# A causal attention whose scores stay unmasked: GpSimd sets the exponentials of later keys to zero, with new orders at four stages' ends and constants built earlier

## The chip, the cores and the metric

One Trainium2 chip, all 8 cores. Every core runs the same program on two of the 16 batches of 128 tokens; the cores do not talk to each other. The metric is device microseconds of the slowest core, the median of several runs. Engines are called PE (TensorE), DVE (VectorE), ACT (ScalarE), POOL (GpSimd) and SP (SyncE, which issues the DMAs). SBUF is the on-chip memory, PSUM the memory that PE writes its products into (8 banks of 128 x 512 f32).

## The reference

Eight sublayers, each added to its input: four attentions against a fixed context of 128 x 64 (A0 to A3) and four feed-forward networks (F0 to F3).

```python
x = x + xattn0(layernorm(x), ctx)      # A0: 16 heads of 16 over 4 key groups, then a product with Wc
x = x + moe0(layernorm(x))             # F0: shared part and 8 experts of 176, weights of the best 2
x = x + xattn1(layernorm(x), ctx)      # A1: 32 heads of 8
x = x + moe1(layernorm(x))             # F1: shared part and 32 experts of 128, best 8
x = x + xattn2(layernorm(x), ctx)      # A2: the causal one, below
x = x + ffn2(layernorm(x))             # F2: ternary weights, RMS norm of the hidden values
x = x + xattn1(layernorm(x), ctx)      # A3: as A1
x = x + moe3(layernorm(x))             # F3: as F0, sigmoid scores

def xattn2(q, latent):                 # 16 heads of 16
    qh, (kh, vh) = heads(q @ Wq.T), heads(latent @ Wkv_expand.T)
    scores = qh @ kh.T / 4
    scores = where(tril, scores, finfo.min)   # a query sees keys up to its own place
    return concat(softmax(scores) @ vh) @ Wout.T
```

Every expert is computed for every token and multiplied by the token's weight for it (zero for those not chosen).

## The kernel before

The program is written engine by engine, with semaphores by hand; each engine runs its own list in order, and waits stand in that list. The stages are A0, F0, A1, F1, A2, F2, A3, F3, one after the other; every product on PE is in f32 or in its rounded form f32r, and the important ones are made of a high and a low part.

**Attention.** Queries are handled in four units of 128 columns of the model (`n`). For each unit PE turns the queries (stage T), computes scores for the row maxima (F; DVE reduces them in `attention`, the L1086 rows), turns the queries with the maxima in them (R), computes the scores with keys on the partitions (S, `scores`, into bank 2 or 3), ACT takes the exponential into EX (four buffers), and PE multiplies it with the values (P, `values`, L1393). After that ACT copies the result (OT), PE turns it back (O, L1428) and DVE divides by the sum. `order` and `ORDER` write out the order: P of one half unit stands right behind S of the next, and in the first half of the stage F, T and R of later units stand between them. In A2 the keys are those of the model's own heads (`own_kv`), eight half units in all, and a mask is laid under the scores with a product of its own: `IDENTR` with MQ ahead of F (L1363) and `IDENTR` with MK ahead of S (L1378). `causal_mask` makes both masks on POOL in F0 (the i of `HOUSE_AT` and the next, L472 to L474), `rounded_mask` rounds them on ACT (L692, at the i of `MASKS_AT`).

**What else runs in A2.** The ternary weights of F2 are made in 12 chunks; two fall into A2. Of each chunk's steps, POOL does the subtraction Qd and the addition Qr there (L574, L577) and DVE the rest (L1051 Qs, L1058, L1064, L1068); in F0 and F1 DVE does them all.

**Feed-forward.** `experts` walks over blocks of 128 hidden units. For each, PE does gate and up products (L1475, L1477), ACT the silu (L795), DVE the product of both into AV (`mul`, L1123), in F0 and F3 also the token's weight (`weigh`, L1130), and two blocks later PE the down product (L1516, L1518). The second half of `gate_up(i)` waits for `mul(i - 2)`. In F1 each down product goes to a bank of its own, and DVE adds it to X with the token's weight (`add`, L1155), one block behind the down product; `down(i)` waits for `add(i - 2)`. The last blocks have code of their own: `last_downs` (L1542, L1549) goes over the three last blocks for token tile 0, signals `half` so that DVE can finish that tile, and then over the same blocks for tile 1.

**Weights.** SP loads a block (WS), ACT rounds it (`split_high`, WH, L664), POOL subtracts to get the low part (`split_low`, WL, L543, two instructions of 128 x 256).

**Constants.** `whose_units` makes SEL8, the matrix that spreads an expert's weight over its hidden units, with small fills and selections and one wide copy (L553 to L561); `group_ones` makes GROUP for the ternary sums (L590 to L593). Before, POOL makes them between the `split_low` calls at F0's start.

Of F2, ACT makes square and high part of each block (`hidden_high`, L801, L803), DVE the low part (`low`, L1136), and `squares` on PE sums the squares (L1525, L1528) for the norm that `finish` needs. Where PE has to wait for long, `keep_clock` gives it products without use (L1279).

Of the kernel before, what the change touches and what calls it, by code (L numbers as in the profile page):

```python
# [15 lines left out]
F32R = mybir.dt.float32r  # L16
# [5 lines left out]
P = 128  # L22
NT = 2
T = NT * P
D = 256
# [173 lines left out]
def weighed(f):  # L199
# [16 lines left out]
MASKS_AT = (10, 12)  # L216
# [28 lines left out]
def build(nc, x, ctx, lw, bias_c, bias_r, bias_g, wb, qw, out):  # L245
    stack = ExitStack()
    with stack:
# [20 lines left out]
        MK = sb("MK", [P, 4 * P], F32R)  # L268
# [184 lines left out]
        def _(pool):  # L453
# [14 lines left out]
            def causal_mask(n):  # L468

                held, of_query, of_key = ((KK, 1, -1), (AO, -1, 1))[n]  # L470
                masks = held[:].rearrange("p t d -> p (t d)")
# [3 lines left out]
                                        pattern=[[0, 4], [of_key, P]], channel_multiplier=of_query).then_inc(S.mask, 1)  # L475
# [27 lines left out]
            def housekeeping(i):  # L503

                if i == HOUSE_AT:
                    pool.wait_ge(S.o, UNITS)
                    pool.wait_ge(S.gate, 1)
                    causal_mask(0)
                if i == HOUSE_AT + 1:
                    causal_mask(1)  # L510
# [58 lines left out]
            def quant(stage, c):  # L569

                k = c % 2
                if stage == "Qd":
                    pool.wait_ge(S.q_s, c + 1)
                    nc.gpsimd.tensor_tensor(QD[:, k], QS[:, k], QU[:, k], ALU.subtract).then_inc(S.q_d, 1)  # L574
                if stage == "Qr":
                    pool.wait_ge(S.q_d, c + 1)
                    nc.gpsimd.tensor_tensor(QS[:, k], QU[:, k], QD[:, k], ALU.add).then_inc(S.q_r, 1)  # L577
# [34 lines left out]
            values("A0")  # L612
            for idx in range(SPLIT_IN_A0):
                split_low(idx)
# [12 lines left out]
            group_ones()  # L627
            split_low(SPLIT_IN_A0 + 1)
            whose_units()
# [29 lines left out]
        def _(act):  # L659
# [30 lines left out]
            def rounded_mask(n):  # L690
                act.wait_ge(S.mask, 2)
                nc.scalar.copy((MQ, MK)[n][:], (KK, AO)[n][:].rearrange("p t d -> p (t d)")).then_inc(S.mask, 1)  # L692

# [96 lines left out]
            def experts(f):  # L790
# [6 lines left out]
                def hidden_high(i):  # L797
# [4 lines left out]
                    ge(act, S.dn, n - 2)  # L802
                    nc.scalar.copy(AH[:, n % 3], AV[:, n % HELD]).then_inc(S.ah, 1)  # L803
# [6 lines left out]
                for i in range(f.n):  # L810
# [14 lines left out]
                    if f is F0 and i in MASKS_AT:  # L825
# [865 lines left out]
```

## Time and profile before

| | us |
|---|---|
| median of 3 runs | 316.68 (315.62 to 317.95) |
| the profiled execution's own time | 315.59 |
| its span, first to last instruction | 313.9 |

The span is that of the slowest core; the others lie between 313.1 and 313.9. Times within the rows are microseconds from the span's start. The chain of waits goes back from the last instruction to whatever released it, and so shows which work sets the end. The timeline lists each engine's instructions, with the idle time before one in brackets and the engine that ended it. Matmul ends are modelled, and a matmul that starts behind an idle time shows a longer duration.

Stages by time: A0 7 to 27, F0 28 to 72, A1 73 to 103, F1 104 to 191, A2 193 to 220, F2 223 to 240, A3 242 to 271, F3 271 to 311.

### The profile page before, as it was taken

What the parts mean: (1) busy time and instruction counts of PE and PEld (TensorE: products, weight loads), DVE (VectorE), ACT (ScalarE), POOL (GpSimd) and SP (SyncE); (2) the same over time, 40 slices, a digit from 0 to 9 for tenths busy, and PEclk for the clock granted to TensorE, in tenths of its full rate; (3) what the DMA queues carried; (4) which work ended last, traced back from release to release, by engine and by line L of the source; (5) the groups of instructions that cost most, each with busy time, mean ns of one, the idle gap of its engine ahead of it and who ended that gap; (6) DMA issues with size and microseconds to landing.
All of it is one profiled execution on the core that took longest, in us unless ns stands there. A gap on an engine that the chain in (4) does not pass through costs nothing.

```text
span 313.9 us, 6213 instructions; the slowest of 8 cores (313.1 to 313.9 us)
## 1 busy us (share of the span) xinstructions
PE 294.1 (94%) x2102; PEld 242.1 (77%) x2102; DVE 203.9 (65%) x527; ACT 158.9 (51%) x338; POOL 129.6 (41%) x218
## 2 busy tenths in 40 slices
PE   6798989999999999999999998999999999999996
PEld 4656988886555799999999986777798555699994
DVE  4645765798943476989989876564576865444232
ACT  3694553762686534566664433566274477343410
POOL 5094985892130016877756562050102221003600
PEclk9999999999999899999999999999999999999999
DMA  6564362865031006677778883000000031003200
GB/s 149 186 142 146 103 158 67 219 180 133 0 102 33 1 19 163 177 200 198 191 173 212 200 205 82 2 2 0 0 3 1 2 100 36 0 5 99 69 0 33
DMA packets 21038, 29.76 MB, mean 95 GB/s; under 512 B 2832, under 2 KB 11408, under 8 KB 20880
## 3 DMA queue, kind: packets, MB, share of 16 engines
q1 hardware_dynamic: 21008, 29.37, 36.4%
q8 instruction: 17, 0.28, 0.4%
q14 instruction: 13, 0.11, 0.1%
HBM read 29.10 MB, written 0.26 MB: 94 GB/s over the span
## 4 chain that ended last, share of the span: by engine, by line
PE 78%; DVE 8%; ACT 6%; issue 5%; DMA 1%; POOL 1%; SPq 0%; DVEq 0%; ACTq 0%; POOLq 0%
PE B L1475 18%; PE B L1516 9%; PE B L1477 9%; PE B L1518 5%; PE B L1279 5%; PE B L1393 4%; PE B L1376 4%; PE B L1367 4%; PE B L1354 3%; PE B L1428 2%; PE B L1472 2%; DVE QX L1086 2%; PE B L1335 1%; DMA X<-x 1%; PE B L1492 1%
## 5 line engine op out<-in xcount | busy, mean ns | idle before, releaser
L543 POOL TENSOR_TENSOR WL<-WS,WH 128x256 fp32r<-128x256 f32 x124 | 89.1, 743 | 87.2 <-ACT WH L664 86.5
L1475 PE MATMUL B<-XT,WH 128*128 128x256 f32 x496 | 110.6, 303 | 1.3 <-DVE AV L1123 1.3
L1475 PEld LDWEIGHTS B<-XT,WH 128*128 128x128 f32 x496 | 82.8, 191 | 3.3 <-DVE AV L1123 1.5
L795 ACT ACTIVATE SIL<-B 128x256 f32<-128x256 f32 x70 | 27.0, 385 | 76.6 <-PE B L1475 73.1
L1477 PE MATMUL B<-XT,WL 128*128 128x256 f32 x248 | 65.2, 284 | 0.0
L1123 DVE TENSOR_TENSOR AV<-B,SIL 128x256 f32<-128x256 f32 x70 | 29.4, 422 | 34.6 <-PE B L1475 30.0
L1477 PEld LDWEIGHTS B<-XT,WL 128*128 128x128 f32 x248 | 47.6, 192 | 1.1
L1086 DVE TENSOR_REDUCE QX<-B 128x4 fp32r<-128x512 f32 x48 | 31.5, 688 | 15.1 <-PE B L1367 14.4
L664 ACT CAST WH<-WS 128x512 fp32r<-128x512 f32 x62 | 37.7, 617 | 0.0
L1516 PE MATMUL B<-WD,AV 128*128 128x256 f32 x136 | 34.9, 380 | 0.5 <-DVE X L1155 0.5
L747 ACT ACTIVATE EX<-B 128x512 f32<-128x512 f32 x48 | 29.0, 604 | 12.5 <-PE B L1376 8.3
L1279 PE MATMUL B<-KS_A,IDENTR 128*128 128x512 f32 (+1 forms) x124 | 34.6, 397 | 0.0
L479 POOL TENSOR_TENSOR RS<-VE,HALF 128x1 f32<-128x1 f32 x16 | 9.1, 570 | 51.7 <-DVE VE L883 51.7
L1155 DVE SCALAR_TENSOR_TENSOR X<-B,WGT,X 128x256 f32<-128x256 f32 x60 | 26.0, 474 | 0.1
L1516 PEld LDWEIGHTS B<-WD,AV 128*128 128x128 f32 x136 | 23.2, 189 | 3.0 <-DVE AV L1123 0.9
L1279 PEld LDWEIGHTS B<-KS_A,IDENTR 128*128 128x128 f32 x124 | 21.2, 189 | 4.3 <-issue 1.6
L1354 PE MATMUL B<-IDENT,QX 128*128 128x128 f32 x128 | 19.5, 276 | 3.7 <-ACT KS_A L676 1.9
L1518 PE MATMUL B<-WD,AV 128*128 128x256 f32 x88 | 21.9, 379 | 0.0
L1393 PE MATMUL B<-EX,VU_A 128*32 128x128 f32 x384 | 20.4, 285 | 0.7 <-ACT EX L747 0.7
L1354 PEld LDWEIGHTS B<-IDENT,QX 128*128 128x128 f32 x128 | 14.8, 140 | 7.6 <-ACT KS_A L676 2.4
L1376 PE MATMUL B<-QXT,KS_A 128*128 128x512 f32 x40 | 19.7, 492 | 1.0 <-ACT QXT L740 1.0
L1367 PE MATMUL B<-KS_A,QXT 128*128 128x512 f32 (+1 forms) x48 | 16.6, 398 | 1.6 <-ACT QXT L733 0.6
(191 smaller groups left out, 438.2 us busy)
## 6 DMA issues: line engine op xcount, KB each, us to landing
WS<-wb SPq DMA_DIRECT2D x62, 256.0 KB, 3.6
WD<-wb SPq DMA_DIRECT2D x62, 128.0 KB, 3.9
QA<-qw SPq DMA_DIRECT2D x12, 256.0 KB, 4.9
LW<-lw SPq DMA_DIRECT2D x1, 1072.0 KB, 9.8
X<-x SPq DMA_DIRECT2D x2, 128.0 KB, 3.1
out<-X SPq DMA_DIRECT2D x2, 128.0 KB, 2.0
BC<-bias_c SPq DMA_DIRECT2D x1, 128.0 KB, 9.5
CTX<-ctx SPq DMA_DIRECT2D x1, 64.0 KB, 2.2
```

What stands on the lines that cost most here:

```text
L543: last = nc.gpsimd.tensor_tensor(WL[:, idx % RING, cols], WS[:, idx % RAW, cols], WH[:, idx % RING, cols].bitcast(F32), ALU.subtract)
L664: nc.scalar.copy(WH[:, idx % RING], WS[:, idx % RAW]).then_inc(S.whi, 1)
L1086: nc.vector.tensor_reduce(maxima, of_step, AX, ALU.max).then_inc(S.mx, 1)
L1123: nc.vector.tensor_tensor(AV[:, n % HELD], B[2 + n % 2][:, 0:T], SIL[:, n % 3], ALU.mult).then_inc(S.mul, 1)
L1279: nc.tensor.matmul(bank[:, 0:of.shape[1]], by, of, start=True, stop=True)
L1354: last = nc.tensor.transpose(bank[:, tokens(j)], QX[:, n, tokens(j)].bitcast(F32), IDENT[:])
L1376: last = nc.tensor.matmul(B[2 + s % 2][:], KS1[a.keys][:, n, tokens(s)], QXT2[:, n % 2], start=True, stop=True)
L1393: last = nc.tensor.matmul(B[6 + n % 2][bass.ts(j, STRIP), tokens(s)], values_of, EX[:, (q0 + s) % 4, tokens(j)], start=True, stop=True, sk ...
L1475: last = nc.tensor.matmul(bank[:, 0:T], WH[:, k, at], x, start=first, stop=final)
L1477: nc.tensor.matmul(bank[:, 0:T], WL[:, k, at], x, start=False, stop=False)
L1516: last = nc.tensor.matmul(B[4 + n % 2][:, bass.ts(t, D)], hidden, WD[:, idx % RING], start=True, stop=True)
L1518: last = nc.tensor.matmul(B[6 + t][:, 0:D], hidden, WD[:, idx % RING], start=i == 0, stop=i == f.n - 1)
```

## The change

1. A2's scores are no longer masked: MK and its product are gone (8 products of 128 x 512), and POOL sets the exponentials of keys behind the query to zero in place, by a selection over EX (`masked`, 128 x 512, once for each half unit). P in A2 waits for that selection (`em`) where it waited for the exponential. The mask MQ under the maxima stays; `causal_mask` makes one mask, `rounded_mask` rounds one, at i = 12.
2. A2's Qd and Qr go from POOL to DVE.
3. `whose_units` and `group_ones` go from F0's start to A0, behind a wait for the second unit of queries.
4. In an attention, PE's wait for rounded keys and values stands behind the first T, not ahead of it.
5. F1's last `mul` and the `add` before it change places on DVE.
6. F2's last high part goes from ACT to DVE; `last_downs` has new orders in F0, F2 and F3.

The order of instructions on POOL from the values of A0 to F0's splits. Before, the constants (GROUP, WHOSE, SEL) stand among the weight splits of F0:

```order
L590 MEMSET GROUP 128x128
L593 MEMSET GROUP 64x64 x2
L543 TENSOR_TENSOR WL<-WS,WH 128x256 x2
L553 MEMSET WHOSE 128x112
L556 MEMSET WHOSE 32x112
L557 AFFINE_SELECT WHOSE<-WHOSE 32x112
L559 AFFINE_SELECT WHOSE<-WHOSE 32x112
L556 MEMSET WHOSE 32x112
L557 AFFINE_SELECT WHOSE<-WHOSE 32x112
L559 AFFINE_SELECT WHOSE<-WHOSE 32x112
L561 CAST SEL<-WHOSE 128x1792
L543 TENSOR_TENSOR WL<-WS,WH 128x256 x8
```

Now they stand in A0, ahead of the first eight splits:

```order
L497 COPY VU_A<-CTX 128x8x16
L557 MEMSET WHOSE 128x112
L560 MEMSET WHOSE 32x112
L561 AFFINE_SELECT WHOSE<-WHOSE 32x112
L563 AFFINE_SELECT WHOSE<-WHOSE 32x112
L560 MEMSET WHOSE 32x112
L561 AFFINE_SELECT WHOSE<-WHOSE 32x112
L563 AFFINE_SELECT WHOSE<-WHOSE 32x112
L565 CAST SEL<-WHOSE 128x1792
L583 MEMSET GROUP 128x128
L586 MEMSET GROUP 64x64 x2
L547 TENSOR_TENSOR WL<-WS,WH 128x256 x8
```

Eleven fills, selections and copies have moved up, and in F0 the splits of blocks 4 to 9 (twelve instructions) follow each other without them.

DVE at the end of F1, before (L1155 is `add`, L1123 `mul`):

```order
L1123 TENSOR_TENSOR AV<-B,SIL 128x256
L1155 SCALAR_TENSOR_TENSOR X<-B,WGT,X 128x256 x2
L1123 TENSOR_TENSOR AV<-B,SIL 128x256
L1155 SCALAR_TENSOR_TENSOR X<-B,WGT,X 128x256 x4
L1201 SCALAR_TENSOR_TENSOR X<-B,WGT,X 128x256 x2
L879 BN_STATS ST<-X 128x6
```

and now (L1153 and L1118 are the same two):

```order
L1118 TENSOR_TENSOR AV<-B,SIL 128x256
L1153 SCALAR_TENSOR_TENSOR X<-B,WGT,X 128x256 x4
L1118 TENSOR_TENSOR AV<-B,SIL 128x256
L1153 SCALAR_TENSOR_TENSOR X<-B,WGT,X 128x256 x2
L1201 SCALAR_TENSOR_TENSOR X<-B,WGT,X 128x256 x2
L874 BN_STATS ST<-X 128x6
```

The addition of block 30 has gone ahead of the last `mul`; that of block 31 alone stands behind it.

DVE in A2, before, from the first Qs on (L1086 are the reductions for the maxima):

```order
L1051 TENSOR_SCALAR QS<-B 128x512
L1086 TENSOR_REDUCE QX<-B 128x4 x2
L1058 TENSOR_TENSOR QM<-QD,QU 128x512
L1064 TENSOR_TENSOR QM<-QM,QS 128x512
L1068 TENSOR_TENSOR WQ<-QM,QG 128x512
L1051 TENSOR_SCALAR QS<-B 128x512
L1086 TENSOR_REDUCE QX<-B 128x4 x2
L1098 RECIPROCAL RD<-B 128x8
```

and now:

```order
L1046 TENSOR_SCALAR QS<-B 128x512
L1081 TENSOR_REDUCE QX<-B 128x4 x2
L1050 TENSOR_TENSOR QD<-QS,QU 128x512
L1053 TENSOR_TENSOR QM<-QD,QU 128x512
L1056 TENSOR_TENSOR QS<-QU,QD 128x512
L1059 TENSOR_TENSOR QM<-QM,QS 128x512
L1063 TENSOR_TENSOR WQ<-QM,QG 128x512
L1046 TENSOR_SCALAR QS<-B 128x512
L1081 TENSOR_REDUCE QX<-B 128x4 x2
L1093 RECIPROCAL RD<-B 128x8
```

Two 128 x 512 operations, QD and QS, have come in ahead of the second Qs and of the last two reductions (and two more in the second chunk). PE's last part of A2, before:

```order
L1378 MATMUL B<-MK,IDENTR 128x512
L1380 MATMUL B<-QXT,KS 128x128 x4
L1354 MATMUL B<-IDENT,QX 128x128 x4
L1393 MATMUL B<-EX,VU_A 32x128 x4
L1378 MATMUL B<-MK,IDENTR 128x512
L1380 MATMUL B<-QXT,KS 128x128 x4
L1393 MATMUL B<-EX,VU_A 32x128 x4
L1428 MATMUL B<-IDENT,OT 128x128 x2
L1378 MATMUL B<-MK,IDENTR 128x512
L1380 MATMUL B<-QXT,KS 128x128 x4
L1393 MATMUL B<-EX,VU_A 32x128 x4
```

and now:

```order
L1379 MATMUL B<-QXT,KS 128x128 x4
L1354 MATMUL B<-IDENT,QX 128x128 x4
L1395 MATMUL B<-EX,VU_A 32x128 x4
L1379 MATMUL B<-QXT,KS 128x128 x4
L1395 MATMUL B<-EX,VU_A 32x128 x4
L1431 MATMUL B<-IDENT,OT 128x128 x2
L1379 MATMUL B<-QXT,KS 128x128 x4
L1395 MATMUL B<-EX,VU_A 32x128 x4
L1379 MATMUL B<-QXT,KS 128x128 x4
```

Each MK product is gone from its place ahead of the four score products (L1379 now); P (L1395 now) stands where it stood, and waits for POOL's selection of its half unit.

The diff, cut to its core:

```diff
@@ gpsimd
+            def masked(a, n, s):
+                q0 = a.step + n * a.ng
+                pool.wait_ge(S.ex, q0 + s + 1)
+                view = EX[:, (q0 + s) % 4].rearrange("p (h q) -> p h q", h=4)
+                nc.gpsimd.affine_select(out=view, in_=view, compare_op=ALU.is_ge, fill=0.0, base=0,
+                                        pattern=[[0, 4], [1, P]], channel_multiplier=-1).then_inc(S.em, 1)
...
             def beside_attention(a):
-                for stage, n, _ in ORDER[a]:
-                    if stage == "Qs":
-                        quant("Qd", n)
-                        quant("Qr", n)
+                for stage, n, s in ORDER[a]:
+                    if stage == "S" and ATT[a].own_kv:
+                        masked(ATT[a], n, s)
...
             values("A0")
+            pool.wait_ge(S.qlo, 2)
+            whose_units()
+            group_ones()
             for idx in range(SPLIT_IN_A0):
                 split_low(idx)
...
             split_low(SPLIT_IN_A0)
-            group_ones()
             split_low(SPLIT_IN_A0 + 1)
-            whose_units()
@@ scalar
-                    ge(act, S.dn, n - 2)
-                    nc.scalar.copy(AH[:, n % 3], AV[:, n % HELD]).then_inc(S.ah, 1)
+                    if i < f.n - 1:
+                        ge(act, S.dn, n - 2)
+                        nc.scalar.copy(AH[:, n % 3], AV[:, n % HELD]).then_inc(S.ah, 1)
@@ vector
                         for part in ("Qd", "Qr", "Qo"):
-                            quant(part, n)
+                            quant(part, n, None, True)
...
                 def low(i):
                     n = f.step + i
+                    ge(dve, S.dn, n - 2)
+                    if i == f.n - 1:
+                        dve.wait_ge(S.mul, n + 1)
+                        nc.vector.tensor_copy(AH[:, n % 3], AV[:, n % HELD]).then_inc(S.ah, 1)
                     dve.wait_ge(S.ah, i + 1)
...
+                    if f is F1 and i == f.n - 1:
+                        add(i - LAG - 1)
                     mul(i)
@@ tensor
-                        nc.tensor.matmul(B[2 + s % 2][:], IDENTR[:], MK[:], start=True, stop=False, skip_group_check=True)
                         for j in range(4):
                             last = nc.tensor.matmul(B[2 + s % 2][:, tokens(j)], KS2[:, n, j, s], QXT2[:, n % 2, tokens(j)],
-                                                    start=False, stop=True, skip_group_check=True)
+                                                    start=True, stop=True, skip_group_check=True)
...
-                    pe.wait_ge(S.ex, q0 + s + 1)
+                    if a.own_kv:
+                        pe.wait_ge(S.em, n * a.ng + s + 1)
+                    else:
+                        pe.wait_ge(S.ex, q0 + s + 1)
...
-                pe.wait_ge(S.k2, a.keys == "A1" and 2 or 1)
-                pe.wait_ge(S.vu, {"A0": 1, "A1": 2, "A2": 3}[a.keys])
-                for stage, n, s in ORDER[a.name]:
+                for k, (stage, n, s) in enumerate(ORDER[a.name]):
+                    if k == 1:
+                        pe.wait_ge(S.k2, a.keys == "A1" and 2 or 1)
+                        pe.wait_ge(S.vu, {"A0": 1, "A1": 2, "A2": 3}[a.keys])
...
                 def last_downs():
-                    for t in range(NT):
-                        for i in range(f.n - 1 - LAG, f.n):
...
+                    if f is F3:
+                        for i in range(f.n - 1 - LAG, f.n):
+                            idx = f.w + i
+                            pe.wait_ge(S.sw, routed_at(f, i) + 1)
+                            pe.wait_ge(DSEM[idx % RING], 16 * (idx // RING + 1))
+                            for t in range(NT):
+                                last = nc.tensor.matmul(B[6 + t][:, 0:D], AV[:, (f.step + i) % HELD, tokens(t)], WD[:, idx % RING],
+                                                        start=False, stop=i == f.n - 1)
+                                if t == 0 and i == f.n - 1:
+                                    last.then_inc(S.half, 1)
+                            last.then_inc(S.dn, 1)
+                        return
+                    one, two, three = range(f.n - 1 - LAG, f.n)
+                    fill = [(1, one), (1, two)] if f is F2 else [(1, one)]
+                    for t, i in [(0, one), (0, two)] + fill + [(0, three)] + [(1, two), (1, three)][len(fill) - 1:]:
```

## Rows read from the trace of the kernel before

**Rows 1.** The profile page: the chain that ended last, by engine.
```profile
PE 78%; DVE 8%; ACT 6%; issue 5%; DMA 1%; POOL 1%; SPq 0%; DVEq 0%; ACTq 0%; POOLq 0%
```

**Rows 2.** Timeline of A0's start: start us, us, engine, line, operation [idle before <- releaser].
```profile
7.23 1.17 ACT L676 CAST KS_A<-B 49x512 fp32r<-49x512 f32 x2
...
8.07 0.29 DVE L1042 TENSOR_TENSOR QX<-XN,QX 128x128 fp32r<-128x128 f32 x1
...
8.45 0.66 PE L1354 MATMUL B<-IDENT,QX 128*128 128x128 f32 x4 [1.92 <-ACT KS_A L676]
...
11.53 0.34 DVE L887 TENSOR_SCALAR XN<-X,MV,RS 128x128 f32<-128x128 f32 x1
...
13.25 0.50 PE L1376 MATMUL B<-QXT,KS_A 128*128 128x512 f32 x1 [0.31 <-ACT QXT L740]
```

**Rows 3.** Timeline of GpSimd at F0's start.
```profile
34.79 0.20 POOL L553 MEMSET WHOSE<- 128x112 f32 x1
...
36.89 1.68 POOL L561 CAST SEL<-WHOSE 128x1792 fp32r<-128x1792 f32 x1
38.53 4.18 POOL L543 TENSOR_TENSOR WL<-WS,WH 128x256 fp32r<-128x256 f32 x6
```

**Rows 4.** Timelines of VectorE, TensorE and ScalarE at F0's start.
```profile
36.96 1.64 DVE L985 TENSOR_TENSOR R<-R,R 128x16 f32<-128x16 f32 x1
...
39.33 0.65 DVE L993 TENSOR_TENSOR WTS<-R,WTS 128x16 fp32r<-128x16 f32 x1
39.90 0.74 DVE L1123 TENSOR_TENSOR AV<-B,SIL 128x256 f32<-128x256 f32 x2
...
40.36 0.39 PE L1475 MATMUL B<-XT,WH 128*128 128x256 f32 x1 [1.26 <-DVE AV L1123]
...
35.37 0.61 ACT L664 CAST WH<-WS 128x512 fp32r<-128x512 f32 x1
```

**Rows 5.** Timeline of VectorE at F3's start, the same routing.
```profile
279.59 0.17 DVE L985 TENSOR_TENSOR R<-R,R 128x16 f32<-128x16 f32 x1
```

**Rows 6.** Timeline of F1's end, TensorE and VectorE.
```profile
184.48 1.02 PE L1516 MATMUL B<-WD,AV 128*128 128x256 f32 x4
...
187.31 1.85 DVE L1155 SCALAR_TENSOR_TENSOR X<-B,WGT,X 128x256 f32<-128x256 f32 x4
...
188.32 2.08 PE L1516 MATMUL B<-WD,AV 128*128 128x256 f32 x8 [0.52 <-DVE X L1155]
...
190.51 0.48 DVE L1201 SCALAR_TENSOR_TENSOR X<-B,WGT,X 128x256 f32<-128x256 f32 x1 [0.50 <-PE B L1516]
```

**Rows 7.** A2's tail: pieces of the chain, then ScalarE's timeline.
```profile
212.26 0.23 PE B L1378
...
216.25 0.43 PE B L1378
216.68 0.40 PE B L1380 x4
217.08 0.36 PE B L1393 x8
...
217.11 0.60 ACT L747 ACTIVATE EX<-B 128x512 f32<-128x512 f32 x1 [0.32 <-PE B L1380]
```

**Rows 8.** Timelines of GpSimd and VectorE in F0, where a selection meets a subtraction.
```profile
45.98 0.64 POOL L474 TENSOR_SCALAR_AFFINE_SELECT KK<-KK 128x512 f32<-128x512 f32 x1
...
46.31 0.58 DVE L1055 TENSOR_TENSOR QD<-QS,QU 128x512 bf16<-128x512 bf16 x1
```

**Rows 9.** Timeline between F2 and A3.
```profile
242.82 0.29 DVE L1042 TENSOR_TENSOR QX<-XN,QX 128x128 fp32r<-128x128 f32 x1
...
243.79 0.60 PE L1354 MATMUL B<-IDENT,QX 128*128 128x128 f32 x4
```

**Rows 10.** Timeline of F3's end.
```profile
307.81 3.13 PE L1549 MATMUL B<-WD,AV 128*128 128x256 f32 x12
...
310.97 0.42 DVE L1229 TENSOR_TENSOR X<-B,X 128x256 f32<-128x256 f32 x1 [0.87 <-PE B L1549]
```

More of the change, by code:

```diff
@@ L215 @@
 HOUSE_AT = 5
-MASKS_AT = (10, 12)
+MASK_AT = 12
 KEYS2_AT = 4
@@ L466, in identity, with causal_mask @@
                 const(nc.gpsimd.memset(HALF[:], -0.5))
-            def causal_mask(n):
-                held, of_query, of_key = ((KK, 1, -1), (AO, -1, 1))[n]
-                masks = held[:].rearrange("p t d -> p (t d)")
+            def causal_mask():
+                masks = KK[:].rearrange("p t d -> p (t d)")
                 const(nc.gpsimd.memset(masks, 0.0))
@@ L474, in causal_mask @@
                 nc.gpsimd.affine_select(out=view, in_=view, compare_op=ALU.is_ge, fill=NEG, base=0,
[L475 removed]
+                                        pattern=[[0, 4], [-1, P]], channel_multiplier=1).then_inc(S.mask, 1)
+            def masked(a, n, s):
[4 more added lines that the diff above has]
+                                        pattern=[[0, 4], [1, P]], channel_multiplier=-1).then_inc(S.em, 1)
             def root(k, t):
@@ L688, in first_exp, with rounded_mask @@
                 nc.scalar.activation(ONE_EXP[:, k], ONES[:], ACT.Exp)
-            def rounded_mask(n):
-                act.wait_ge(S.mask, 2)
-                nc.scalar.copy((MQ, MK)[n][:], (KK, AO)[n][:].rearrange("p t d -> p (t d)")).then_inc(S.mask, 1)
+            def rounded_mask():
+                act.wait_ge(S.mask, 1)
+                nc.scalar.copy(MQ[:], KK[:].rearrange("p t d -> p (t d)")).then_inc(S.mask, 1)
             def high(name, *tiles):
@@ L824, in experts @@
                         keys("A1", B[5])
-                    if f is F0 and i in MASKS_AT:
-                        rounded_mask(MASKS_AT.index(i))
+                    if f is F0 and i == MASK_AT:
+                        rounded_mask()
                     for stage, c in quant_stages(f, i):
@@ L1531, in last_downs @@
                 def last_downs():
-                    for t in range(NT):
+                    if f is F3:
                         for i in range(f.n - 1 - LAG, f.n):
-                            n = f.step + i
-                            if f is F2:
-                                if t == 0:
-                                    if i == f.n - 1:
-                                        squares()
-                                    pe.wait_ge(S.al, i + 1)
-                                w, res = WQ[:, bass.ds(N_GU + i * D, D)], B[6 + t][:, 0:D]
-                                nc.tensor.matmul(res, AH[:, n % 3, tokens(t)], w, start=False, stop=False)
-                                last = nc.tensor.matmul(res, AL[:, n % 3, tokens(t)], w, start=False, stop=i == f.n - 1)
-                            else:
-                                idx = f.w + i
-                                if t == 0:
-                                    pe.wait_ge(S.sw, routed_at(f, i) + 1)
-                                    pe.wait_ge(DSEM[idx % RING], 16 * (idx // RING + 1))
-                                last = nc.tensor.matmul(B[6 + t][:, 0:D], AV[:, n % HELD, tokens(t)], WD[:, idx % RING],
-                                                        start=False, stop=i == f.n - 1)
-                            if t:
-                                last.then_inc(S.dn, 1)
-                        if t == 0:
@@ new lines, in last_downs @@
+                            last.then_inc(S.dn, 1)
[3 more added lines that the diff above has]
+                    for t, i in [(0, one), (0, two)] + fill + [(0, three)] + [(1, two), (1, three)][len(fill) - 1:]:
+                        n = f.step + i
+                        if f is F2:
+                            if t == 0:
+                                if i == three:
+                                    squares()
+                                pe.wait_ge(S.al, i + 1)
+                            w, res = WQ[:, bass.ds(N_GU + i * D, D)], B[6 + t][:, 0:D]
+                            nc.tensor.matmul(res, AH[:, n % 3, tokens(t)], w, start=False, stop=False)
+                            last = nc.tensor.matmul(res, AL[:, n % 3, tokens(t)], w, start=False, stop=i == three)
+                        else:
+                            idx = f.w + i
+                            if t == 0:
+                                pe.wait_ge(S.sw, routed_at(f, i) + 1)
+                                pe.wait_ge(DSEM[idx % RING], 16 * (idx // RING + 1))
+                            last = nc.tensor.matmul(B[6 + t][:, 0:D], AV[:, n % HELD, tokens(t)], WD[:, idx % RING],
+                                                    start=False, stop=i == three)
+                        if t:
+                            last.then_inc(S.dn, 1)
+                        elif i == three:
@@ L1613, in _ @@
             keep_clock(IDLE_WQ, B[6], IDENTR[:], KS1["A1"][:, 0])
-            pe.wait_ge(S.mask, 4)
+            pe.wait_ge(S.mask, 2)
             attention(ATT["A2"])
```

16 lines of the change are left out of this document (2 added, 14 removed), and 2 rows, old and new, of the table SEMAPHORES.

## The prediction

> **What bounds the kernel now.** I read the chain of waits first: 78% of it is PE, 8% DVE, 6% ACT, and POOL ends only 1% [rows 1]. So work taken from POOL pays only where DVE or PE stood still for it, and such places have to be looked for one by one. I then went through the timeline at each place that the diff touches, and looked at the brackets: who was idle, and for whom. Five places come out: A0's start, F0's fourth block, F1's end, A2, and the last downs of F2 and F3. The forecast is a sum over them, in microseconds, against the profiled execution's 315.59. The median of the three runs is 316.68, 1.1 more; I take the differences over unchanged and give the result on the median's scale.
>
> **F0's start, -1.0.** The reader should lay two timelines side by side. DVE's L985 is an operation on 16 columns and takes 1.64 [rows 4]; in F3, where POOL is idle, the same one takes 0.17 [rows 5]. In F0 it ends at 38.60, 0.03 after POOL's wide copy into SEL ends at 38.57 [rows 3]. The next two end just behind POOL's following subtractions (0.70 each, 4.18 for six), L993 at 39.98 [rows 3, 4]. So DVE with its operands in SBUF stands still while POOL runs a copy or a subtraction. Behind it waits the second `mul` at 39.90, and behind that PE in the fourth block's up products, idle for 1.26 until 40.36 [rows 4].
> The change takes WHOSE and SEL away from here. POOL then reaches the splits of blocks 6 and 7 earlier, but those wait for ACT's rounding, which ends at 35.98 [rows 4]; four subtractions of 0.70 then run from 36.0 to 38.9. They still hold DVE: the routing's last operation ends with the fourth of them, at about 38.9, and not at 39.98. `mul` follows at once, and PE goes on at about 39.35: 1.0 earlier. Bounds: 1.26, the whole idle time, if DVE gets in between two subtractions; and 0.3, if the routing loses one turn more and waits for a fifth subtraction of 0.70. I take 1.0, since in the rows each operation of DVE loses just one turn. The second mask's fill, selection and rounding lie beside work that PE does not wait for: 0.
>
> **A0's start, 0.** PE turns the first queries at 8.45, after 1.92 of idling for ACT's copy of the keys, which ends at 8.40 [rows 2]. The queries were there earlier. With the wait behind the turn, PE turns them during that copy, and ACT's next copy starts at about 8.45 instead of 8.45 + 0.66 and a handover of 0.03: 0.69 earlier. That alone would be worth -0.69.
> But the constants now start when DVE's second unit is ready, at 8.36 [rows 2]. The wide copy stood 2.10 behind the first fill and ended 3.78 behind it [rows 3], so it runs from 10.5 to 12.2. DVE normalises the third unit at 11.53 before, 0.69 earlier now, at 10.84 [rows 2]: inside the copy. If L887 is held as L985 was, it ends at about 12.4. ACT rounds that unit ahead of its copy of QXT, in its own order, so the first score product starts at about 13.2, and before it was 13.25 [rows 2]: the gain is gone, and nothing is lost, since the reductions behind (0.5 late) have slack again at the next turn. L887 is a tensor-scalar operation, and no row shows one beside a POOL copy; the nearest are L985 and L993 [rows 4]. Bounds -0.69 and +0.2 (a fill of GROUP comes first as well). I take 0.
> The Trainium skill ("SBUF — State Buffer", "Who interferes with whom") says that the port pair of DVE and GpSimd is an exclusive lock for a whole instruction, and counts tensor-scalar operations among those that take it. By that rule this place gives 0, without it -0.69.
>
> **F1's end, -0.55.** The reader looks for PE's 0.52 before 188.32, released by `add`: `down(32)` waits for `add(30)`, which starts at 187.31 behind the last `mul` [rows 6]. The block that it adds was done by 185.50 [rows 6]. With `add(30)` ahead of `mul(33)`, it ends before the last gate and up products do, and PE goes on at 187.8. `add(31)` then starts when its down product ends, at 187.85, and takes half of 1.85, to 188.75; `down(33)` runs from there, 0.86 and the first matmul's 0.28, to 189.9, and DVE's last step starts at 189.95, not at 190.51. That is -0.55. Bounds -0.6 and -0.4 (0.15 for handovers that the rows do not show). `mul(33)` is not delayed, since it waits for PE anyway.
>
> **A2, -0.3.** Eight MK products go; each costs 0.23 to 0.43 of PE [rows 7]. The first lies ahead of a wait for DVE: 0. The next four come ahead of the last turn R and shorten PE's way to it by 1.3. But R waits for the last reduction, and ahead of it DVE now has Qd and Qr as well, 0.4 to 0.6 each (0.58 where a selection was beside, which ended at 46.62, 0.27 before it) [rows 8]. A selection holds DVE just as a subtraction does. With 0.84 for both and 0.3 of such waits, R starts only 0.35 earlier, not 1.3.
> In the tail PE did a step in 0.43 + 0.40 + 0.36 = 1.19 [rows 7]. Now 0.76 is left, but P follows its own score product by the exponential's 0.60 [rows 7], the selection's 0.64 [rows 8] and three handovers, 1.35 together. One step is in between, so two steps take 1.35 + 0.36 + 0.40 = 2.1, or 1.06 each, against 1.19. The last P has nothing to hide behind and starts 0.7 later. Over four steps these cancel. So of the 0.35 the tail leaves all but what DVE's second Qd to WQ take by holding a selection back: they overlap two of the last selections, and half a selection lost in all would be 0.3. I count 0.05, since most of it lies in PE's own time. So -0.3. Bounds: -0.9, if POOL and DVE never meet and R is not late; +0.5, if both late selections wait for a whole operation and R gains nothing. I take the value near the lower, since all its parts have rows.
>
> **F2 and F3, 0 and -0.35.** In F2 the fill stands behind the wait that idles PE, so squares and norm come 0.47 later. The queries of A3 were ready at 243.11 and PE, busy with products without use, took them at 243.79 [rows 9]: 0.2 of cover is left. 0; if the cover goes, +0.2. In F3, PE's last twelve matmuls take 3.13, from 307.81 to 310.94 [rows 10]. Four such take 1.02 in F1 [rows 6], some 0.16 of it run-out, so 0.215 each; twelve without a stop would take 2.75, and 0.38 is the stop for the last weighted block; with both tiles of the two earlier blocks ahead of that stop it has work throughout, and DVE's last addition moves from 310.97 to 310.6, the store with it. -0.35; bounds -0.4 and 0 (if the two stores, now issued closely behind each other, hold each other up).
> F0's own fill changes nothing: DVE, and not PE, ends that stage.
>
> **Sum.** -1.0 + 0 - 0.55 - 0.3 + 0 - 0.35 = -2.2: 313.4 for the profiled execution, 314.5 on the median's scale. The bounds add up to -3.8 (-1.26 - 0.69 - 0.6 - 0.9 + 0 - 0.4) and +0.2 (-0.3 + 0.2 - 0.4 + 0.5 + 0.2 + 0).
>
> **Rivals.**
> Free ports. DVE and POOL do not hold each other in the new places: A0 gives its 0.69, F0 its 1.26, A2 0.9. Sum -0.7 - 1.25 - 0.55 - 0.9 - 0.4 = -3.8: 312.9. For it speaks that POOL's fills in F0 did not hold DVE; against it L985 and L993, and that the copy in A0 falls just on the third unit. Chance 0.2.
> Gains given back. Each stage ends on another engine's wait that was hidden by less than I think, as R in A2 or the DVE work at F0's end, so that half of -2.2 is left: 315.6. For it: only 0.2 of cover in F2, DVE at F0's end near its limit. Chance 0.23.
> The selection becomes A2's chain. PE cannot run a step ahead, and all eight P wait for the whole of exponential and selection: 8 x (0.64 + 0.1) = 5.9 added, eight MK of about 0.33 = 2.6 taken, +3.3 instead of -0.3, and in sum +1.4: 318.1, slower than before. It decides where PE reaches P before POOL has ended the selection; in the first half of A2 products of F, T and R stand between S and P, which speaks against it; in the tail nothing does. Chance 0.05.
> The forecast, 314.5, has 0.52.
>
> **How the numbers follow.** About 1% (3.2 us) is what a measurement of this kernel tells from no change. The range 312.5 to 316.3 reaches from a little past the free ports to a little past the gains given back, and short of the upper bounds' sum, 316.9. Faster by over 1% (under 313.5) is most of the free ports and the lower edge of the forecast: 0.25. Slower by over 1% needs more than the selection's case: 0.04. The rest, 0.71, is within 1%.
>
> **What would show it.** F0: L985 near 0.2 to 0.7, PE's idle time before the fourth block's up products 0.3 instead of 1.26. A0: ACT's first QXT copy at 8.45, L887 of the third unit 1.3 long or more, the first score product at 13.2. F1: no idle time before `down(32)`, about 0.1 before `down(33)`. A2: eight selections of 0.64, some longer; R of the last unit waiting for DVE; PE idle by some 0.3 before the tail's P. F3: no stop in the last twelve passes. The prediction is wrong if A0's first score product comes before 12.8, if PE's idle time in F0 stays above 0.8, or if A2 from its first score product to the last P is longer than before.

## The result and the profile after

The changed kernel takes 313.45 us in the median of four runs against 316.48 for the kernel before (four runs now), a ratio of 0.9885 with a 95% interval of 0.986 to 0.991. One of its four runs took 332.72 with several cores of a die at a much lower clock; such runs count in that median (without it: 313.34) but are left out of the interval and of every comparison below. The forecast was 314.5, so the time lies in the range and 1.0 below the forecast, and "faster by over 1%", to which I gave 0.25, is what came. The profiled execution takes 312.27 against 315.59.

To see where the time went I cut the span of every core at the same events: DVE's first normalisation (XN) of a stage, or in F1 and F3 that of the second tile. From one core to the next these stretches repeat to a few hundredths, except where a core's clock differs, in A0 (up to 0.17) and in the last stretch, which ends with the stores (39.43 to 39.67 after). "Half clock" means that PE's granted clock was 1.2 GHz and not 2.4 for a while.

| stretch, us | before | changed | changed, core with half clock there | forecast |
|---|---|---|---|---|
| first XN to F0 (A0) | 23.45 | 23.45 to 23.62 | | 0 |
| F0, to A1 | 43.33 | 42.23 | 43.25 (cores 1, 4, 7) | -1.0 |
| A1 | 31.25 | 31.10 | | 0 |
| F1 from its second tile, to A2 | 88.10 (all cores with half clock) | 86.14 | | -0.55 |
| A2 and what follows, to F2 | 31.39 | 30.97 | | -0.3 |
| F2 and A3's start | 24.08 | 24.04 | | 0 |
| rest of A3 | 25.72 | 25.72 | | 0 |
| F3 from its second tile to the end | 39.98 | 39.48 | | -0.35 |

Two things stand out: F1's 1.96, far more than 0.55, and A1's 0.15, where nothing was forecast. The list of cores (us from the first to the last instruction, mean granted TensorE clock) says where to look. Before, all eight had a clock of 0.995. After:

```profile
core 1: 310.4 us, clock 0.995
core 2: 309.3 us, clock 1.000
...
core 7: 310.6 us, clock 0.995
```

The windows around the two places show it: after the window and its length, PE's busy time (matmuls), then PEclk, the granted clock as a share of 2.4 GHz, then DMA. Of the kernel before, core 2, at F1's start:

```profile
105.00:106.00 1.00, 0.59 (x5) 1.00 0.00 0
106.00:107.00 1.00, 0.86 (x7) 0.84 0.00 0
107.00:108.00 1.00, 1.00 (x6) 0.50 0.00 0
108.00:109.00 1.00, 1.00 (x7) 0.50 0.06 16
109.00:110.00 1.00, 1.00 (x6) 0.50 0.00 0
110.00:111.00 1.00, 1.00 (x10) 0.95 0.00 0
```

Of the changed kernel, core 7, at F1's start and at F0's:

```profile
106.00:107.00 1.00, 1.00 (x11) 1.00 0.00 0
```
```profile
33.00:34.00 1.00, 1.00 (x6) 0.50 0.25 68
34.00:35.00 1.00, 1.00 (x7) 0.50 0.84 278
35.00:36.00 1.00, 1.00 (x6) 0.50 0.95 122
```

So before, every core ran at 1.2 GHz for 3.4 us at F1's start, six or seven matmuls in a microsecond instead of eleven; after, three cores do that at F0's start and five nowhere. Ahead of the fall PE had been partly idle (busy 0.59 of the microsecond from 105). But an idle time alone does not tell who falls: after, core 7 was busy 0.45 of the same microsecond at F1's start and kept its clock. I had read the clock of before as part of what stays. The stages, one by one:

A0, DVE, POOL and PE of core 7. The wide copy into SEL runs from 10.19 to 11.87, and the third unit's L882, 0.34 before [rows 2], takes 1.62 and ends 0.24 behind it. On the other cores it takes 1.46 to 1.62, and 0.87 and 0.90 on the two where it started later in the copy. The first score product comes 6.71 behind the first XN, on all cores 6.55 to 6.71; before it was 6.66.

```profile
6.26 0.34 DVE L882 TENSOR_SCALAR XN<-X,MV,RS 128x128 f32<-128x128 f32 x1
...
10.49 1.62 DVE L882 TENSOR_SCALAR XN<-X,MV,RS 128x128 f32<-128x128 f32 x1
```
```profile
10.19 1.68 POOL L565 CAST SEL<-WHOSE 128x1792 fp32r<-128x1792 f32 x1
```
```profile
12.97 0.51 PE L1376 MATMUL B<-QXT,KS_A 128*128 128x512 f32 x1 [1.08 <-ACT QXT L734]
```

F0 on core 2, which kept its clock. The routing's operation on 16 columns takes 0.26 where it took 1.64, the next two 0.65 and 0.66, and PE idles 0.23 where it idled 1.26 [rows 4].

```profile
36.61 0.26 DVE L980 TENSOR_TENSOR R<-R,R 128x16 f32<-128x16 f32 x1
36.90 0.65 DVE L987 CAST WTS<-R 128x16 fp32r<-128x16 f32 x1
37.59 0.66 DVE L988 TENSOR_TENSOR WTS<-R,WTS 128x16 fp32r<-128x16 f32 x1
38.18 0.74 DVE L1118 TENSOR_TENSOR AV<-B,SIL 128x256 f32<-128x256 f32 x2
```
```profile
38.64 0.39 PE L1478 MATMUL B<-XT,WH 128*128 128x256 f32 x1 [0.23 <-DVE AV L1118]
```

F1's end on core 7: the first eight of the twelve down products run without a stop, and 0.20 is left before the last four, against 0.52 before the first of the last eight [rows 6].

```profile
184.92 1.89 PE L1519 MATMUL B<-WD,AV 128*128 128x256 f32 x8
187.01 1.10 PE L1519 MATMUL B<-WD,AV 128*128 128x256 f32 x4 [0.20 <-DVE X L1153]
```

A2's tail on core 7: the last turn R at 209.64, 19.24 behind the stage's first XN, then P waits twice for POOL's selection. On core 5 of before R stood at 212.73, 20.04 behind the first XN, and P waited for nothing there.

```profile
212.73 0.63 PE L1354 MATMUL B<-IDENT,QX 128*128 128x128 f32 x4
```

```profile
209.64 0.66 PE L1354 MATMUL B<-IDENT,QX 128*128 128x128 f32 x4
...
212.63 0.43 PE L1395 MATMUL B<-EX,VU_A 128*32 128x128 f32 x8 [0.27 <-POOL EX L480]
...
215.04 0.43 PE L1395 MATMUL B<-EX,VU_A 128*32 128x128 f32 x8 [0.49 <-POOL EX L480]
```

F3's end on core 7: the twelve last matmuls run in 2.75 where they took 3.13 [rows 10]. The last addition, the second of the two in its row, starts at 307.85, 2.14 behind the start of the last weighting. On core 5 of before that was 2.51 (from 308.46 to 310.97 [rows 10]), so it is 0.37 less.

```profile
308.46 0.42 DVE L1130 TENSOR_TENSOR AV<-B,AV 128x256 f32<-128x256 f32 x1
```
```profile
305.05 2.75 PE L1542 MATMUL B<-WD,AV 128*128 128x256 f32 x12
```
```profile
305.71 0.42 DVE L1125 TENSOR_TENSOR AV<-B,AV 128x256 f32<-128x256 f32 x1
307.41 0.86 DVE L1229 TENSOR_TENSOR X<-B,X 128x256 f32<-128x256 f32 x2 [1.28 <-PE B L1542]
```

### The profile page after: what moved, and what is told of

Same layout as the page of the kernel before. It is cut to its first block, busy times and chain, and to the rows that moved or that the text cites. A ratio compares the mean times of both kernels' runs of the same rounds, so it can differ in the third digit from the quotient of the medians.

```text
span 310.6 us, 6201 instructions; the slowest of 8 cores (309.2 to 310.6 us)
## 1 busy us (share of the span) xinstructions
PE 292.8 (94%) x2094; PEld 240.9 (78%) x2094; DVE 204.8 (66%) x532; ACT 158.2 (51%) x336; POOL 129.2 (42%) x220
## 4 chain that ended last, share of the span: by engine, by line
PE 75%; DVE 10%; ACT 6%; issue 5%; DMA 1%; POOL 1%; SPq 0%; DVEq 0%; ACTq 0%; POOLq 0%
PE B L1478 18%; PE B L1519 9%; PE B L1480 9%; PE B L1279 5%; PE B L1521 5%; PE B L1376 4%; PE B L1395 4%; PE B L1367 4%; PE B L1354 3%; DVE QX L1081 2%; PE B L1475 2%; PE B L1431 2%; PE B L1335 1%; ACT EX L741 1%; DMA X<-x 1%
## 5 line engine op out<-in xcount | busy, mean ns | idle before, releaser
L547 POOL TENSOR_TENSOR WL<-WS,WH 128x256 fp32r<-128x256 f32 x124 | 89.2, 742 | 85.4 <-ACT WH L658 84.8
L1118 DVE TENSOR_TENSOR AV<-B,SIL 128x256 f32<-128x256 f32 x70 | 29.6, 422 | 34.5 <-PE B L1478 29.5
L1153 DVE SCALAR_TENSOR_TENSOR X<-B,WGT,X 128x256 f32<-128x256 f32 x60 | 26.0, 475 | 0.5 <-PE B L1519 0.4
L1395 PE MATMUL B<-EX,VU_A 128*32 128x128 f32 x384 | 20.5, 285 | 1.5 <-POOL EX L480 0.8
```

Of the source, the lines that this page charges most:

```text
L547: last = nc.gpsimd.tensor_tensor(WL[:, idx % RING, cols], WS[:, idx % RAW, cols], WH[:, idx % RING, cols].bitcast(F32), ALU.subtract)
L1395: last = nc.tensor.matmul(B[6 + n % 2][bass.ts(j, STRIP), tokens(s)], values_of, EX[:, (q0 + s) % 4, tokens(j)], start=True, stop=True, sk ...
```

## Experiments

Each was read by the same table of stretches, at equal clock.

**c1: the constants back in F0.**
```
 values("A0")
-pool.wait_ge(S.qlo, 2)
-whose_units()
-group_ones()
...
 split_low(SPLIT_IN_A0)
+group_ones()
 split_low(SPLIT_IN_A0 + 1)
+whose_units()
```

> The changed kernel with WHOSE, SEL and GROUP back at F0's start, all else as changed. My theory: POOL's wide copy holds DVE wherever it runs. So F0 gets back 1.1 us (L985 1.6 us long again, PE idle 1.2 before the fourth block's up products), and A0, now without the copy beside DVE's third unit, gives what the moved wait is worth: first score product 5.9 us behind the first XN instead of 6.56, so 0.65 earlier. Net +0.4 to +0.5 against the changed kernel on cores with the same clock. Rival (the wait ahead of A0's queue is worth nothing, because PE is held by the keys' copy on ACT anyway): first score product stays at 6.5 behind the first XN, and the kernel is 1.1 slower than the changed one. Second rival (F0's gain comes from something other than WHOSE and SEL): F0 is as short as in the changed kernel.

Measured: F0 43.30 to 43.37 on all cores, A0 22.82 to 22.87 on five of them and up to 23.30 on the others. On core 1 the long operation is back, and PE idles for it:

```profile
36.44 1.64 DVE L979 TENSOR_TENSOR R<-R,R 128x16 f32<-128x16 f32 x1
```
```profile
39.86 0.39 PE L1477 MATMUL B<-XT,WH 128*128 128x256 f32 x1 [1.30 <-DVE AV L1117]
```

So the constants' place is worth 1.1 in F0, and the moved wait 0.6 in A0, which the copy beside DVE's third unit takes back. Cores at a clock of 1.000 take 309.9, 0.4 more than those of the changed kernel, as expected. The time came out far worse than that: ratio 0.9964 (0.9933 to 0.9996) to the kernel before, with a mean clock near 0.983 on the slowest core in eight of nine runs. Three profiled cores had 6.8 us of half clock at F1's start (89.2 instead of 86.14), and the same three again at A2's end, right behind the P's that wait for the selection (31.93 instead of 30.96). In the other profiles with this A2 no core fell there.

**c2: the constants one unit later.**
```
-pool.wait_ge(S.qlo, 2)
+pool.wait_ge(S.qlo, 3)
```

> The changed kernel with the constants started one unit later: POOL waits for DVE's third unit instead of its second, so that the wide copy runs while DVE has only reductions out of PSUM. My theory: L882 of the third unit is 0.34 long again, the first score product comes 5.9 us behind the first XN (6.56 in the changed kernel, 6.66 before), F0 stays as it is; 0.5 to 0.7 faster than the changed kernel. Rival (reductions out of PSUM are held by the copy as well, or POOL's splits are now late for F0): nothing gained, or F0's first block 0.5 or more late.

Measured: A0 22.85 on six cores, F0 unchanged, 42.2 at full clock. On the two others A0 took 23.23 and 23.62: PE's first turn there stood 1.59 and 1.98 behind the first XN, on the six 0.98 to 1.23. Why is open; the keys' copy ended 1.8 behind the first XN on all eight. Core 4:

```profile
10.52 0.34 DVE L882 TENSOR_SCALAR XN<-X,MV,RS 128x128 f32<-128x128 f32 x1
```
```profile
13.71 1.69 POOL L565 CAST SEL<-WHOSE 128x1792 fp32r<-128x1792 f32 x1
```
```profile
14.44 1.29 DVE L1081 TENSOR_REDUCE QX<-B 128x4 fp32r<-128x512 f32 x2 [0.95 <-PE B L1367]
```

The reductions out of PSUM take their usual 1.29 beside the same copy. Median 312.31, ratio 0.9855 (0.9789 to 0.992) to the kernel before.

**c3: A2 as before.**
```
 nc.tensor.matmul(B[2 + s % 2][:], IDENTR[:], MK[:], start=True, ...)
 ...
-pe.wait_ge(S.em, n * a.ng + s + 1)
+pe.wait_ge(S.ex, q0 + s + 1)
```
and with it both masks, no `masked`, and Qd and Qr on POOL.

> The changed kernel with A2 (and the subtraction and addition of the routing's quantised weights) as before: MK products on PE, no selection, Qd and Qr on POOL. My theory: from F1's end to the first XN of F2 0.4 us longer than in the changed kernel (as long as before), and A1's stage 0.15 longer if the Qd and Qr on DVE are what made it shorter. Rival (A1's 0.15 comes from the moved wait for keys and values): A1 as short as in the changed kernel, A2 0.4 longer all the same. Sum +0.4 to +0.6 against the changed kernel.

Measured: A2 31.23 on all cores, between the changed 30.97 and the 31.39 of before; A1 stays at 31.10. The selection, with Qd and Qr on DVE, is worth 0.27, and 0.16 of A2's gain has another cause; the rival for A1 holds. Ratio 0.9897 (0.9812 to 0.9982).

**c4: F1's additions in the old order.**
```
-if f is F1 and i == f.n - 1:
-    add(i - LAG - 1)
...
-if LAG + 1 <= i < f.n - 1:
+if i >= LAG + 1:
```

> The changed kernel with F1's last additions in the order of before. Between the first XN of F1's second tile and the first XN behind F1 the changed kernel has 86.13 us on every core without the half clock there, and before has 88.11 with it. Theory: 0.48 of the difference is the order of the additions and 1.46 the half clock of 3.4 us at F1's start. Then this kernel has 86.6 on cores without that stretch and 88.1 on cores with it. Rival (the order alone made nearly all of the 1.95, by the chain of additions being behind from early on): 87.5 or more without any half clock in F1.

Measured: 86.59 on the five cores without a half clock in F1, 88.09 on the three with it. The order is worth 0.45, the half clock there costs 1.50. Ratio 0.991 (0.9883 to 0.9937).

**c5: the last downs in the old order** (`last_downs` as before, for F0, F2 and F3; the edit for F3 is shown).
```
-for i in range(f.n - 1 - LAG, f.n):
-    for t in range(NT):
+for t in range(NT):
+    for i in range(f.n - 1 - LAG, f.n):
```

> The changed kernel with the last downs of F0, F2 and F3 in the order of before. Theory: only F3's order counts. From the first XN of F3's second tile to the end 39.97 instead of 39.48 us (as before), F0, F2 and A3 unchanged (42.23, 24.05, 25.72): 0.4 to 0.5 slower at the same clock. Rival (F0's fill, one tile's product earlier, is part of F0's 1.08): F0 42.4 or more.

Measured: F3 39.72 to 39.98, 39.83 on average, against 39.43 to 39.67 for the changed kernel; F0 42.22. So F3's order gives 0.3 to 0.4. The other 0.15 of the table's 0.5 lies behind the last addition, in the end of the stores, which scatters by that much. F2 with A3's start was not unchanged as expected: 24.12 to 24.22, where the changed kernel has 24.03 to 24.13. Ratio 0.9881 (0.9825 to 0.9936).

**c6: the wait ahead of the queue again.**
```
-for k, (stage, n, s) in enumerate(ORDER[a.name]):
-    if k == 1:
-        pe.wait_ge(S.k2, ...)
-        pe.wait_ge(S.vu, ...)
+pe.wait_ge(S.k2, ...)
+pe.wait_ge(S.vu, ...)
+for stage, n, s in ORDER[a.name]:
```

> The changed kernel with the wait for keys and values ahead of the whole queue of each attention again. Theory: it is what made A1's stage 0.15 and A2's 0.17 shorter than the rest of the change explains, since each starts with a turn that needs neither. So A1 31.25 and A2 31.13 us; A0 with the wait and with the wide copy after DVE's third unit was normalised: 23.45 to 23.6, as in the changed kernel, since either of the two alone costs the 0.65. Rival (A1's 0.15 comes from F0's end or from Qd and Qr on DVE): A1 stays at 31.10.

Measured: A1 31.25, A2 31.13, A0 23.45 to 23.51. That is the 0.15 and the 0.16. A3, which the expectation did not name, starts later as well: F2 with A3's start takes 24.09 to 24.23. Two runs, 313.25 and 314.27, give no interval. In A1 keys and values had been ready for long. First the changed kernel, core 2, A1's first turn and the operation that it waits for; then c6, core 1:

```profile
72.56 0.66 PE L1354 MATMUL B<-IDENT,QX 128*128 128x128 f32 x4 [0.49 <-DVE QX L1037]
```
```profile
72.21 0.29 DVE L1037 TENSOR_TENSOR QX<-XN,QX 128x128 fp32r<-128x128 f32 x1
```
```profile
72.82 0.63 PE L1354 MATMUL B<-IDENT,QX 128*128 128x128 f32 x4 [0.69 <-DVE QX L1037]
```
```profile
72.27 0.29 DVE L1037 TENSOR_TENSOR QX<-XN,QX 128x128 fp32r<-128x128 f32 x1
```

With two semaphores on it the turn starts 0.06 behind the end of what it waits for, with four 0.26, though the two others had been reached. On all eight cores it is 0.05 to 0.06 in the changed kernel, 0.25 to 0.27 in c6. The Trainium skill ("Perfetto Trace Analysis", "Identifying Dependency Chains") says that an instruction which waits for several engines may have waiting instructions put in ahead of it. That fits the 0.20, but no row here shows those instructions.

**c7 and c8: PE filled where it idles ahead of F1 and of F0**, on top of c2.
```
 # c7, in turn(), behind F1's second tile
+elif name == "F1":
+    keep_clock(2, B[1], IDENTR[:], KS1["A1"][:, 0])
 # c8
-IDLE_TURN = {..., "F0": 13, ...}
+IDLE_TURN = {..., "F0": 17, ...}
```

> The kernel with the later constants (c2), and two products without use on PE behind the turn of F1's second tile, where it idles for 0.56 us ahead of the half clock at F1's start. Theory A (the half clock in F1 follows from that idle time): no core has it in F1 any more, and the fast runs have no core over 310.2. Theory B (it depends on the light work of the whole stretch from A1's end on, or on when the chip looks): some cores still have it, and F1 takes 87.6 us there, 86.14 elsewhere; the median stays within 0.3 of c2's 312.3.

> The kernel with the later constants (c2), and four more products without use on PE ahead of the turn of F0's second tile (17 instead of 13), where it idles for 0.53 us. Theory A (F0's half clock follows from that idle time): no core has the half clock at 32 to 36 us, F0 takes 42.2 on every core. Theory B: some cores still have it (F0 43.25), the median stays within 0.3 of c2's. If the four do not fit into the idle time, A0's stage is up to 0.1 longer.

Measured, c7: no core with a half clock in F1 (c2's profile had two), two in F0, and two at F3's start (40.9 and 41.0 instead of 39.5); c8: one in F0 (43.28), four in F1 (87.63). c8's filler did not end F0's. For F1 c7 proves nothing, since the changed kernel's first profile had none there without filler. The runs took 311.96 to 312.52 and 311.90 to 312.12, and c2's 311.75 to 312.36: no gain that these runs show. The ratios are 0.985 (0.9813 to 0.9886) and 0.9844 (0.9802 to 0.9887).

**c9 and c10: one part alone on the kernel before**, the constants (c1's edit the other way) and the moved wait (c6's edit the other way).

> The kernel before with one part of the change alone: WHOSE, SEL and GROUP made in A0 behind DVE's second unit. Both theories: at the same clock F0 42.25 instead of 43.33 us; A0 23.45 to 23.6 as before or 0.1 more, since the wait for the keys is still ahead of the first turn; all other stages as before; 1.0 less in sum. Theory A (PE's stop of 1.26 in F0 also decides how often PE falls to the half clock later): there are fewer half clock stretches per core than in the kernel before (most cores 1 or 2), the slowest core has mostly one, and the fast runs lie 1.8 to 2.5 below before. Theory B (the stop has no part in it): the gain is 1.0, and as many cores with a clock of 0.989 as before.

> The kernel before with one part of the change alone: the wait for keys and values behind the first turn of each attention. At the same clock A0 22.8 instead of 23.45 us (nothing is beside DVE's third unit here), A1 31.10 instead of 31.25, A2 31.23 instead of 31.40, all other stages as before: 0.97 less in sum. This shifts all later work by as much as the constants' move does, and leaves PE's stop in F0. Theory A (the stop in F0 decides the later half clock): as many half clock stretches as before, and the fast runs 0.7 to 1.2 below before. Theory B' (any shift of the work by about 1 us changes them): fewer, and 1.8 to 2.5 below.

Measured, c9: F0 42.22 on the one core at full clock there, A0 23.47 to 23.51, all else as before; seven cores now fall to the half clock in F0, and six at F3's start. F1, 88.10 before, is 86.57 on all cores, without any edit to it: F1's 1.5 is the clock. Ratio 0.9969 (0.9937 to 1.000); its runs average 316.2 against 317.3 for before in the same rounds, about the 1.1 of the stage, which is theory B's gain and not theory A's 1.8 to 2.5. c10: A0 22.83 to 22.95 on five cores (up to 23.65 on the others), A1 31.10, A2 31.24, as its theory said; its runs average 316.8, 0.5 less than before, under what either A or B' named, and the ratio, 0.9973 (0.9935 to 1.0011), is too wide to choose. 39% of the cores in c9 and 43% in c10 had a mean clock of 0.990 or less, against 54% for before in those rounds, which is fewer than the "as many" of theories B and A.

**c11 and c12: the changed kernel and c2 again.**

> The changed kernel again, beside the kernel before in five rounds, to separate what each core does at the same clock from how often it falls to the half clock. Same-clock theory: stage times as in the first profile (A0 23.45 to 23.62, F0 42.2 or 43.25 with a stretch, A1 31.10, F1 86.14, A2 30.96, F3 39.5), cores at a mean clock of 1.000 at 309.5, and 2.3 below those of the kernel before. Clock theory for the rest: of the cores of all fast runs at most one in five has a mean clock of 0.990 or less, where the kernel before has about half, and the fast runs lie 3.0 to 4.0 below before. Rival (the first comparison was lucky with the clock): as many such cores as before, and 2.2 to 2.8 below.

> The changed kernel with the constants behind DVE's third unit (c2) again, in the same rounds as the changed kernel and the kernel before. Theory: 0.6 faster than the changed kernel core for core at the same clock (309.0 at 1.000), 0.5 to 1.0 in the fast runs, about 312.3 where the changed kernel has 313.0. Rival (the slowest core's half clock swallows it): within 0.3 of the changed kernel.

Measured: the same stretches to 0.05, but for A0 and the stores' end. c11 has one run to compare, 312.73, and so no interval; before took 316.59 and 316.92 beside it. c12 has 312.28 to 312.37, ratio 0.9861 (0.9818 to 0.9903). Three cores of c11 have the half clock in F0, three in F1, two nowhere, and none has a mean clock of 0.990 or less. Put together from all runs that are compared, a core's mean span by its mean clock:

| mean granted clock of the core | before (46 runs) | changed (4 runs) | constants later (6 runs) |
|---|---|---|---|
| 1.000 | 54 cores, 311.8 us | 11 cores, 309.5 | 19 cores, 309.1 |
| about 0.995 | 131 cores, 312.9 | 19 cores, 310.8 | 29 cores, 310.2 |
| 0.990 or less | 183 cores, 314.5 | 2 cores, 311.5 | none |

At equal clock the change is worth 2.3 (cores at 1.000) and 2.1 (about 0.995), and the later constants 0.3 to 0.6 more. The kernel's time is that of the slowest of eight cores. That core had 0.990 or less in 43 of the 46 runs of before, and about 0.995 in three of the four after. What the change gives beyond its 2.1 to 2.3 lies there: 0.8 by the medians, and 1.7 to 1.9 by the means over all these runs, 317.0 and 313.0.

## Why the prediction was right, and where it failed

**The sum at equal clock was near: -2.2 forecast, -2.1 to -2.3 measured on whole cores, and about -2.5 as the sum of stretches.** Term by term:

- F0, -1.0: measured -1.10 (43.33 to 42.23), by the way that was given: L985's stop went, POOL's four subtractions still held the next two operations, PE's idle time went from 1.26 to 0.23.
- A0, 0: right with its mechanism. L882 was 1.46 to 1.62 long on six cores where 1.3 or more was named, and the first score product came 6.55 to 6.71 behind the first XN, where the forecast's 13.2 means 6.61. c1 and c2 show what the place gives without the copy: 0.6. The forecast leaned on the Trainium skill ("SBUF — State Buffer", "Who interferes with whom") for a tensor-scalar operation beside a POOL copy; this trace agrees with 1.62 against 0.34, and reductions out of PSUM were not held, 1.29 for two with the copy and without.
- F1's end, -0.55: measured -0.45, since 0.20 and not 0.1 stayed ahead of `down(33)`.
- A2, -0.3: the selection gave -0.27 (c3), but by two steps that were both off. R came 0.79 earlier and not 0.35: 0.16 of that is the moved wait, and the rest must be that Qd and Qr fitted into time in which DVE waited for PE (argued from the timelines, not tried). The tail lost 0.37 and not 0.05: two P's waited 0.27 and 0.49 for POOL. The step that failed there is "Over four steps these cancel": the tail is a chain of score product, exponential, selection and P, and its end has no step to hide behind.
- F2, 0: the sum held. A3's first normalisation came 0.45 later (18.54 behind F2's first XN instead of 18.09; 0.47 forecast), its third unit did not. c5 and c6, 0.1 worse each, show that the new order and the moved wait of A3 have a share in this that the forecast did not name.
- F3, -0.35: as forecast; -0.37 at the last addition.
- **The term that was missing: the moved wait in A1 and A2, -0.15 and -0.16.** I weighed that edit in A0 alone, because there its semaphore was late. In A1 and A2 it was early, and I took an early wait for a free one: c6 and c10 show that it is not.

**The size of the whole was off by 1.0, and the step that failed is the first one**: "I take the differences over unchanged and give the result on the median's scale." It took the profile before as one sum at one clock. In it every core had a half clock at F1's start that cost 1.50; a mean clock of 0.995 looks like none, and in the page's PEclk line it is a single 8 among nines. The half clock does not stay where it was when work moves, and its price is not the same everywhere: 1.5 in F1 and at F3's start (up to the last addition), 1.0 at A2's end, and 1.0 in F0. There core 7 has lost 1.51 against core 2 by the stage's first down products, and 0.50 of it is back by the next, since core 7 has no stop ahead of the fourth block's up products, where core 2 stands still (0.23 in its row).

**The rivals.** "Free ports" named 312.9, nearer to the 313.45 than my number, and was wrong in each of its parts: A0 gave nothing, F0 1.10 and not 1.26, A2's selection 0.27 and not 0.9. The total alone would have spoken for it. "Gains given back" and "the selection becomes A2's chain" did not come; the second was seen in small, in the tail.

**What stays open** is why the changed kernel falls to the half clock less often. c9 and c10 each lower the share of cores with 0.990 or less from 54% to about 40%, the whole change to 2 of 32 cores, c1 (all but the constants) to 16 of 72, where before had 47% in the same rounds. Neither PE's stop in F0 alone accounts for it, nor one shift of about a microsecond; one profile holds eight cores, and cores with the same work until then fall or don't.
## What to carry to other kernels

Cut the span of every core at fixed events and compare stretch by stretch at equal granted clock, before a total is believed: here most stretches repeat to 0.05 us while the time of the slowest core wanders by more than 1. When POOL's wide copies are moved, look for a place where DVE reads out of PSUM; one unit later was worth 0.6 in the stage, on six of eight cores. Put a wait on the first instruction that needs it, also where it is satisfied long before.

## What the runs showed of the hardware that was not expected

- A half clock stretch of about 3.4 us costs a core 1.0 to 1.5 us, and in eight-core runs the slowest core's share of them goes far to set the time: for the kernel before, cores at 1.000 take 311.8 us, and those at about 0.989, which is what two such stretches give, 314.2.
- Two more semaphores on PE's waiting instruction, both reached long before, put 0.20 us behind the release (0.26 against 0.06).
- Beside a 1.68 us POOL copy DVE's tensor-scalar operation with its operands in SBUF stood still until the copy ended (1.62 for 0.34 in the changed kernel), reductions out of PSUM did not (1.29 for two, in c2).
